# Prologue rows of 512 columns from split weights, pair-1 self features in the prologue, moved turns and values, later GpSimd work

## What was changed

- The narrow fp32 products of the prologue, with the weights as stationary operand and 42 or 40 columns, become products with the rows (high parts and rests side by side) stationary and 512 weight columns moving; the weights are split into high part and rest as for w1. The result has rows, and a small matmul with `adders` turns it and adds the two parts. The splits of w2 and wk lie in `t_hi` and `t_lo`, which are free until the folds.
- xT[1] is loaded in the prologue and `self_rows(1, 0)`, `self_rows(1, 1)` stand there; `value_rows()` comes behind the folds, `turn_edges(0)` ahead of them; pair 0 of the loop has no self features.
- In the loop `turned(2g-1)` stands within `logits(2g)`, and `values(g-1)` ahead of `logits(2g+1)`.
- VectorE's `edge_bias`, `edge_rows`, `edge_cap` stand at the head of a pair, six or five steps at once. GpSimd's `split_lo(g+1)` waits for the shift of tile 2g, `conditions` for that of tile 2g+1.

```diff
             pe.wait_ge(vcq2_ready, 2)
             for k in range(KC):
-                pe.wait_ge(w1_in[k], 16)
-                self20(k, w1_raw, 2 * KC)
-            pe.wait_ge(w1_lo_ready, KC)
+                pe.wait_ge(w1_hi_ready, k + 1)
+                pe.wait_ge(w1_lo_ready, k + 1)
+                both_parts(trP[0:2 * NV, 1, :], vcq2[:, k, :, :], w1_hi[:, k, :], w1_lo[:, k, :], k == 0, False)
             self_rows(0, 0)
             self_rows(0, 1)
...
+            self_rows(1, 0)
+            pe.wait_ge(adders_ready, len(adders))
+            pe.wait_ge(s20_copied, 1)
+            pe.wait_ge(z20_ready, 1)
+            for f in range(KC):
+                last = turn_and_add(trP[:, 0, f * 64:f * 64 + NV], rows_a[:, 0, f * P:(f + 1) * P], NV)
+            last.then_inc(s20T_done, 1)
+            pe.wait_ge(keys2_ready, 2)
             for d in range(ND):
-                pe.wait_ge(wk_in[d], 16)
-                for c in range(KC):
-                    n = d * KC + c
-                    for f in range(KC):
-                        last = mm(sP[1][:, 0, n * N20:(n + 1) * N20], wk_raw[:, d, f, c * P:(c + 1) * P], s20T[:, f, :],
-                                  n == 0 and f == 0, f == KC - 1)
+                for k in range(KC):
+                    pe.wait_ge(wk_hi_ready, d * KC + k + 1)
+                    pe.wait_ge(wk_lo_ready, d * KC + k + 1)
+                    last = both_parts(lgP[0:2 * N20, d, :], keys2[:, k, :, :], wk_hi[d][:, k, :], wk_lo[d][:, k, :],
+                                      k == 0, k == KC - 1)
+                last.then_inc(krow_done, 1)
+            self_rows(1, 1)
+            pe.wait_ge(krow_ready, ND)
...
+            for n in range(ND * KC):
+                last = turn_and_add(trP[:, 0, n * N20:(n + 1) * N20],
+                                    rows_a[0:2 * N20, n // KC, n % KC * P:(n % KC + 1) * P], N20)
...
+            value_rows()
             pe.wait_ge(fold_hi, NFOLD)
...
+            pe.wait_ge(v_ready, ND)
             for g in range(NSG):
-                logits(2 * g, 0, KC)
+                logits(2 * g, 0, 2)
+                if g >= 1:
+                    turned(2 * g - 1)
+                logits(2 * g, 2, KC)
                 if g == 0:
                     consts(1)
                 edges(2 * g)
                 if g >= 1:
-                    turned(2 * g - 1)
-                logits(2 * g + 1, 0, 2)
-                if g >= 1:
                     values(g - 1)
-                else:
-                    value_rows()
-                logits(2 * g + 1, 2, KC)
+                logits(2 * g + 1, 0, KC)
                 edges(2 * g + 1)
-                if g + 1 < NSG:
-                    if g == 0:
-                        pe.wait_ge(v_ready, ND)
+                if 1 <= g < NSG - 1:
                     self_rows(g + 1, 0)
+                if g == 0:
+                    pe.wait_ge(gc_ready, 2 * B)
                 turned(2 * g)
-                if g + 1 < NSG:
+                if 1 <= g < NSG - 1:
                     self_rows(g + 1, 1)
+                if g + 1 < NSG:
                     turn_edges(g + 1)
...
             for g in range(NSG):
                 n = g // 2 + 1
                 more = n < NGR
+                if more:
+                    edge_bias(n, *((0, 6) if g % 2 == 0 else (6, L)))
+                    if g % 2 == 1:
+                        edge_rows(n)
+                        edge_cap(n)
                 shift(2 * g)
-                if more:
-                    edge_bias(n, *((0, 3) if g % 2 == 0 else (6, 9)))
...
             for g in range(NSG):
-                if g + 1 < NSG:
+                if 1 <= g < NSG - 1:
+                    pool.wait_ge(shifted, 2 * g + 1)
                     split_lo(g + 1)
                 if g % 2 == 0 and g // 2 + 1 < NGR:
+                    pool.wait_ge(shifted, 2 * g + 2)
                     conditions(g // 2 + 1)
```

More of the change, by code:

```diff
@@ L80, in build, with in_t @@
         area_b = sb("area_b", [P, ND * KC * F])
[L81 to L86, removed]
+        wq_raw = area_b[:, :].rearrange("p (d c n) -> p d c n", d=ND, c=KC)
+        xT_0, xT_1, xn_0 = sb("xT_0", [P, KC, SN]), sb("xT_1", [P, KC, SN]), sb("xn_0", [P, 2, F])
+        xT_sb = [xT_0[:, :, :], xT_1[:, :, :], area_b[:, 0:KC * SN].rearrange("p (c n) -> p c n", c=KC)]
+        xn_sb = [xn_0[:, :, :], area_b[:, KC * SN:KC * SN + 2 * F].rearrange("p (k n) -> p k n", k=2)]
         area_c = sb("area_c", [P, ND * KC * F])
-        wq_raw = area_c[:, :].rearrange("p (d c n) -> p d c n", d=ND, c=KC)
+        wk_raw = area_c[:, :].rearrange("p (d c n) -> p d c n", d=ND, c=KC)
         wT = area_c[:, 0:NBLK * SN].rearrange("p (e n) -> p e n", e=NBLK)
         outb = area_c[:, NBLK * SN:NBLK * SN + 4 * F].rearrange("p (s r n) -> p s r n", s=2, r=2)
+        def in_t(t, part):
+            return t[:, :, :, :].rearrange("p b c n -> p (b c n)")[:, part * KC * F:(part + 1) * KC * F]\
+                .rearrange("p (c n) -> p c n", c=KC)
+        w2_hi, w2_lo = in_t(t_hi, 0), in_t(t_lo, 0)
+        wk_hi, wk_lo = (in_t(t_hi, 1), in_t(t_hi, 0)), (in_t(t_lo, 1), in_t(t_lo, 0))
         wo_raw = sb("wo_raw", [P, ND, KC, F])
@@ L121, in build @@
         vcq = sb("vcq", [P, 2 * KC, NV])
+        vcq2 = sb("vcq2", [P, 2 * KC, 2, NV], F32R)
+        keys2 = sb("keys2", [P, KC, 2, N20], F32R)
+        adders = {n: sb(f"adder{n}", [2 * n, n]) for n in (NV, N20)}
         z20 = sb("z20", [P, N20])
@@ L151, in build @@
             sem("vcq_zeroed"), sem("sum20_done"), sem("z20_ready"), sem("vcq_ready"))
-        w1_hi_ready, w1_lo_ready = sem("w1_hi_ready"), sem("w1_lo_ready")
+        w1_hi_ready, w1_lo_ready, vcq2_ready = sem("w1_hi_ready"), sem("w1_lo_ready"), sem("vcq2_ready")
+        w2_hi_ready, w2_lo_ready = sem("w2_hi_ready"), sem("w2_lo_ready")
+        wk_hi_ready, wk_lo_ready, adders_ready = sem("wk_hi_ready"), sem("wk_lo_ready"), sem("adders_ready")
+        s20_copied, s20T_done, keys2_ready = sem("s20_copied"), sem("s20T_done"), sem("keys2_ready")
+        krow_done, krow_ready = sem("krow_done"), sem("krow_ready")
         s20_done, s20T_ready, cst_ready, cst2_step = (
@@ L189, in _ @@
                     sp.dma_start(cols_sb[:, :], cols).then_inc(cols_in, 16)
-                if k == 1:
-                    sp.dma_start(xT_sb[0], xT[0]).then_inc(xT_in[0], 16)
+            sp.dma_start(xT_sb[0], xT[0]).then_inc(xT_in[0], 16)
             for k in range(KC):
                 sp.dma_start(w2_raw[:, k, :], w2T[k * P:(k + 1) * P, :]).then_inc(w2_in[k], 16)
+            sp.dma_start(xT_sb[1], xT[1]).then_inc(xT_in[1], 16)
+            for d in range(ND):
+                for k in range(KC):
+                    sp.dma_start(wk_raw[:, d, k, :], wkT[d, k * P:(k + 1) * P, :]).then_inc(wk_in[d * KC + k], 16)
             sp.dma_start(adj_sb[:, :, :, :], adj[0]).then_inc(adj_in, 16)
-            sp.dma_start(wk_raw[:, 0, :, :], wkT[0].rearrange("(c p) n -> p c n", p=P)).then_inc(wk_in[0], 16)
             sp.dma_start(xn_sb[0], xn[0]).then_inc(xn_in[0], 16)
-            sp.dma_start(wk_raw[:, 1, :, :], wkT[1].rearrange("(c p) n -> p c n", p=P)).then_inc(wk_in[1], 16)
             for c in CHUNKS:
@@ L211, in _ @@
             sp.dma_start(adj_sb[:, :, :, :], adj[1]).then_inc(adj_in, 16)
+            sp.wait_ge(fold_done, NFOLD)
+            sp.dma_start(xn_sb[1], xn[1]).then_inc(xn_in[1], 16)
             sp.dma_start(xT_sb[2], xT[2]).then_inc(xT_in[2], 16)
@@ L342, in value_rows, with both_parts, turn_and_add @@
             def value_rows():
-                pe.wait_ge(gc_ready, 2 * B)
                 for d in range(ND):
                     pe.wait_ge(wo_in[d], 16)
+                    pe.wait_ge(fold_hi, NFOLD - 3 + d)
+                    pe.wait_ge(fold_lo, NFOLD - 3 + d)
                     for c in range(KC):
-                        last = mm(sP[1][0:N20, d, :], s20T[:, c, :], wo_raw[:, d, c, :], c == 0, c == KC - 1)
+                        last = mm(foldP[d][0:N20, :], s20T[:, c, :], wo_raw[:, d, c, :], c == 0, c == KC - 1)
                     last.then_inc(v_done, 1)
+            def both_parts(o, a, b_hi, b_lo, start, stop):
+                mm(o, a, b_hi, start, False)
+                return mm(o, a, b_lo, False, stop)
+            def turn_and_add(o, rows, n):
+                return mm(o, rows, adders[n][:, :], True, True)
             pe.wait_ge(x20_in, 16)
@@ L367, in _ @@
             self_rows(0, 0)
             self_rows(0, 1)
-            pe.wait_ge(vcq_ready, 2)
+            pe.wait_ge(vcq2_ready, 4)
             for k in range(KC):
-                pe.wait_ge(w2_in[k], 16)
-                last = self20(KC + k, w2_raw, 2 * KC)
+                pe.wait_ge(w2_hi_ready, k + 1)
+                pe.wait_ge(w2_lo_ready, k + 1)
+                last = both_parts(trP[0:2 * NV, 1, :], vcq2[:, KC + k, :, :], w2_hi[:, k, :], w2_lo[:, k, :],
+                                  False, k == KC - 1)
@@ L394, in _ @@
```

(96 more changed lines are left out.)

61 lines of the change are left out of this document (21 added, 40 removed).

## The computation

```python
vcq = concatenate([v, where(v.sum(-1) == 0, 0, q)], -1)    # [2, 2048, 1024]
self_feat = vcq @ W_self.T + b_self
output = self_feat
for d in range(2):
    A = (adj if d == 0 else swapaxes(adj, 1, 2))[:, :, :20, :]       # [2, 2048, 20, 11]
    cond, vb = A.sum(-1), A @ w_bias + b_bias
    kv = self_feat[:, :20]
    qh = (self_feat @ Wq[d].T + bq[d]).reshape(B, N, 16, 32)
    kh = (kv @ Wk[d].T + bk[d]).reshape(B, 20, 16, 32)
    aff = where(cond > 0, einsum('bnhd,bmhd->bnhm', qh, kh) / sqrt(32), -9e15) + vb
    w = softmax(aff, -1)
    output += einsum('bnhf,hgf->bnhg', einsum('bnhm,bmf->bnhf', w, kv), Wout[d]) + bout[d]
return v + relu(output)
```

## The kernel as it stood

| | |
|---|---|
| median of 3 runs | 354.59 us |
| profiled execution, its own time | 355.63 us |
| its span in the trace | 353.5 us |
| mean granted TensorE clock | 0.955 |
| busy: PE / DVE / ACT / POOL | 329.2 / 271.3 / 130.3 / 88.4 us |

### Its profile

One profiled execution on the slowest core, in us unless ns is written; L12 is line 12 of the kernel. 1 busy time (PEld: TensorE's weight loads), 2 busy tenths in 40 slices (PEclk: granted clock), 3 DMA queues, 4 the chain that ended last, 5 costly groups with the idle time before them and its releaser, 6 DMA issues.

```text
span 353.5 us, 6813 instructions
## 1 busy us (share of the span) xinstructions
PE 329.2 (93%) x2684; PEld 303.0 (86%) x2684; DVE 271.3 (77%) x476; ACT 130.3 (37%) x251; POOL 88.4 (25%) x76
## 2 busy tenths in 40 slices
PE   6999899899999999999999999999999999999934
PEld 6999789659898989899999999999999898989832
DVE  2754383666899699969996999699969996988481
ACT  3120061416262626252626261625253525252311
POOL 4950000431025203420442043205220622020000
PEclk9995599999999999999999999999999999999985
DMA  6994420003341334313431345034503450301011
GB/s 214 403 387 179 180 103 0 3 16 122 106 178 59 121 116 167 121 59 121 164 139 43 121 162 173 6 121 163 178 2 121 162 180 3 119 2 61 0 59 61
DMA packets 15985, 41.48 MB, mean 117 GB/s; under 512 B 2481, under 2 KB 2641, under 8 KB 15954
## 3 DMA queue, kind: packets, MB, share of 16 engines
q1 hardware_dynamic: 15954, 41.05, 32.4%
HBM read 32.48 MB, written 8.39 MB: 116 GB/s over the span
## 4 chain that ended last, share of the span: by engine, by line
DVE 48%; PE 39%; issue 8%; ACT 2%; DMA 1%; SPq 1%; DVEq 0%; ACTq 0%
PE sP L256 17%; PE lgP L256 16%; DVE den L610 6%; DVE area_c L625 5%; DVE area_a L589 5%; DVE cap L565 5%; DVE mx L596 5%; DVE vb L544 4%; DVE sl L580 4%; DVE area_a L614 3%; DVE area_a L598 3%; PE trP L311 3%; DVE rden L612 3%; PE trP L256 3%; DVE vb L540 2%
## 5 line engine op out<-in xcount | busy, mean ns | idle before, releaser
L256 PE MATMUL sP<-xh,w_hi 128*128 128x256 f32 x256 | 74.8, 292 | 0.4 <-DVE w_lo L632 0.4
L256 PE MATMUL sP<-xl,w_hi 128*128 128x256 f32 x256 | 73.4, 287 | 0.0
L256 PE MATMUL sP<-xh,w_lo 128*128 128x256 f32 x256 | 73.3, 286 | 0.0
L256 PE MATMUL lgP<-t_hi,sh 128*128 128x320 f32 x256 | 63.9, 331 | 6.7 <-DVE area_a L589 4.9
L758 POOL TENSOR_TENSOR xl<-area_b,xh 128x1024 fp32r<-128x1024 f32 x10 | 24.1, 2411 | 151.0 <-ACT xh L442 151.0
L256 PE MATMUL lgP<-t_hi,sl 128*128 128x320 f32 x256 | 58.3, 309 | 0.0
L256 PE MATMUL lgP<-t_lo,sh 128*128 128x320 f32 x256 | 58.1, 308 | 0.0
L256 PEld LDWEIGHTS lgP<-t_hi,sh 128*128 128x128 f32 x256 | 40.6, 188 | 20.0 <-issue 10.1
L457 ACT ACTIVATE sh<-sP 128x512 fp32r<-128x512 f32 x32 | 19.1, 597 | 103.3 <-PE sP L256 103.3
L256 PEld LDWEIGHTS sP<-xh,w_hi 128*128 128x128 f32 x256 | 50.0, 195 | 0.6 <-DVE w_lo L632 0.6
L256 PEld LDWEIGHTS sP<-xl,w_hi 128*128 128x128 f32 x256 | 50.0, 195 | 0.0
(11 more groups left out here) (98 smaller groups left out, 481.3 us busy)
## 6 DMA issues: line engine op xcount, KB each, us to landing
out<-area_c SPq DMA_DIRECT2D x32, 256.0 KB, 2.4
adj_sb<-in_adj SPq DMA_DIRECT2D x8, 880.0 KB, 4.5
area_b<-in_xT SPq DMA_DIRECT2D x10, 512.0 KB, 4.1
xn<-in_xn SPq DMA_DIRECT2D x8, 512.0 KB, 5.7
area_b<-in_xn SPq DMA_DIRECT2D x8, 512.0 KB, 4.6
xT<-in_xT SPq DMA_DIRECT2D x6, 512.0 KB, 4.0
area_b<-in_wkT SPq DMA_DIRECT2D x2, 1024.0 KB, 10.8
area_c<-in_wq SPq DMA_DIRECT2D x8, 256.0 KB, 10.8
```

The costliest lines, as they stand in the source:

```text
L256: return nc.tensor.matmul(o, a, b, start=start, stop=stop, skip_group_check=True)
```

## Forecast, written ahead of the run

TensorE, busy for 93% of the span, was taken to bound the kernel. Sum: 354.6 - 7 (prologue) - 2 (value-row wait and clock) + 3 (pair 0) + 1.3 (loop), about 350 us; predicted 350.0 us, range 345.0 to 356.0.

## On the chip

New time over old: 1.0199, so slower.

The changed kernel takes 362.19 us (median of 4 runs, 359.31 to 363.31), the kernel before 355.1 us in the same session (353.71 to 356.45). The ratio is 1.0199, with a 95% interval of 1.0131 to 1.0267: it is slower, by about 7 us. (A fifth execution, of 363.73 us, is not in this median.)

What follows compares the result with a forecast made beforehand.

Steps and rivals of the forecast that it cites:

- the 4.6 us that I had forecast: Whole kernel: the forecast gain, from 354.6 us to about 350 us.
- 17.6 us of narrow products become 5.8 us plus 1.5 us of turns: Prologue: key product (13.9 us) and second half of self product (3.7 us) become 24 wide matmuls, 5.8 us, plus small turns.
- 3.5 us of waits for PSUM copies and splits: Prologue: the wide products add about 3.5 us of waits for ScalarE and VectorE, leaving about 7 us saved.
- 9 (7 and up to 2 for the clock): Prologue: about 7 us saved by the wide products, and 1 to 2 us perhaps given back by the clock.
- A clock that is up before the folds gives back 1 to 2 us: Prologue: TensorE's clock, up before the folds, may give back 1 to 2 us.
- Value rows behind the folds hide a wait of about 1 us: Prologue: value rows moved behind the folds cover a wait of about 1 us.
- Pair 0 costs 3 us: Pair 0, without its fillers: its turn and the next wait for VectorE's shift, exponential and weighting, together about 3 us.
- The loop comes out 1 to 2 us worse, from a wait of 0.4 us a pair for the late split: Loop: new waits in 14 pairs, 5.5 us, against most of 4.2 us of logits waits saved in eleven pairs.
- 5.3 and 4.9: Loop: xl is there 5.3 us after the edges; TensorE has 4.9 us of values and products to fill that time.
- The way to the other side that I named: Late GpSimd split costs 5.5 us and more; low clock doubles the prologue's 5.8 us pair-1 features: 357 us; slower chance 0.15.

## Review

### Why the prediction was wrong

I forecast 350.0 us, 345 to 356 and more likely faster; measured were 362.2 us against 355.1 us.

The main cause: the change made VectorE the bound of the prologue and of the start of pair 0, and put work that is needed late ahead of work that TensorE waits for. In the trace TensorE lost 8.3 us of busy time up to the third mask (VectorE's first pass over the logits of pair 1) and gained 14.9 us of idle time. With the same work in another order, on VectorE and GpSimd above all, the kernel took 354.5 us, 7.7 us less than the changed one and the same as before. In that run the first turn of the edges on TensorE, and its copy on ScalarE, moved along with the VectorE work that they wait for.

That order takes the loss away and still brings none of the 4.6 us that I had forecast: in its trace TensorE has 7.7 us less work to the third mask than in the kernel before and 10.5 us more idle time, 4.3 us of it for the low rest of x from GpSimd and 3.8 us at the edge turn of pair 0, where the self features no longer fill the wait.

By the medians, 2.7 us of the 7.7 belong to the six edge-bias steps ahead of the first mask (359.5 us with them behind it; the executions overlap with those of the changed kernel). The same edit was worth 5.3 us, clear of noise, in the kernel before with the loop part of the change (359.5 and 354.2 us). The other 5.0 us belong to the edge work ahead of the key blocks and to GpSimd's operations beside the key splits, which were moved together; how they share the 5.0 us was not measured. With GpSimd's operations moved alone the kernel was not faster (364.1 us): in its trace they slowed the edge bias instead, which still stood ahead of the key blocks.

Point by point:

- "17.6 us of narrow products become 5.8 us plus 1.5 us of turns." Right in kind. The wide products step every 0.23 us at the full clock, as reckoned, but 0.43 us at the low one, which held for half of the key product: they took 7.1 us, and the turns 2.8 us. Busy time to the third mask fell by 8.3 us, where 17.6 - 5.8 - 1.5 makes 10.3.
- "3.5 us of waits for PSUM copies and splits." This is the term that failed first. The waits ahead of the folds that were not there before are 4.5 us for the rest of x from GpSimd, 3.1 us for the key rows, 1.3 us for a split of w1, 0.9 us for the edge rows, and the 1.4 us before the folds grew to 2.2: 10.6 us together, while two waits of 0.4 us are gone. With this and with 2.5 us more of wait for the first mask, the kernel gained 1.3 us up to the first mask, less the work that moved there, where I had reckoned with 9 (7 and up to 2 for the clock). I had counted the matmuls of the change and not the new work of VectorE, twelve splits of 512 columns more (4.24, 4.85 and 4.18 us for four each), in an engine that had 47 us of work up to the third mask and now has 61. With the self features of pair 1 taken out of that stretch again, 5.8 us of matmuls, the start of the folds moved by less than half a microsecond.
- "A clock that is up before the folds gives back 1 to 2 us." The mean clock to the third mask rose only from 0.88 to 0.91: the long stretch at the low clock became several short ones, each after a wait. Whether this gave anything back was not tested.
- "Value rows behind the folds hide a wait of about 1 us." Right: the 1.1 us wait for `t_hi` is gone.
- "Pair 0 costs 3 us." This failed too. TensorE waits 4.1 us for the first mask, where it waited 1.6 us before, and 3.8 us at the edge turn of pair 0, 6.3 us more in all. And from the first to the third mask its mean clock was 0.81, where it had been 1.00; less the work that left it, this stretch took 7.9 us more, some 0.9 us of it a turn that moved into it. I had reckoned the idle time of a pair without filler, but not that the new order puts six bias steps (2.5 us) ahead of the very first shift, where no logits run that could hide them. Moving just these steps gave 2.7 us by the medians. Of the 3.8 us about 1.3 us are the flags, which VectorE worked beside a sum of GpSimd that the change releases at that very moment.
- "The loop comes out 1 to 2 us worse, from a wait of 0.4 us a pair for the late split." It did not: the waits ahead of the self rows are 1.6 us in eleven pairs at most. In one pair the edges of the first tile end at 95.3 us, the split at 98.01 + 2.41 = 100.42 us and the edges of the second tile at 100.40 us: both take 5.1 us, where I had reckoned 5.3 and 4.9. The loop part alone, with the bias of pair 0 left in place, takes 354.2 us against 354.8 us, which is not to be told from no change. In its trace it gains 1.1 us in pairs 1 to 14; most of the 1.7 us that the last pair gains and of the 1.5 us that pair 0 loses is one turn that moved across the marks.

The way to the other side that I named, a late split and the low clock over the self features, is not what happened: the split cost the loop nothing that shows, and the self features ran at the full clock in the trace (0.12 us a step).

The loss of 7.1 us is gone with the order of the work (its parts, 2.7 and 5.0 us, are differences of medians). The one trace of the changed kernel, of its quickest execution, shows 4.0 us. What the slower executions lost beyond it stays open; in the traces of three kernels with the same work from the folds to the first logits that stretch took 22.1 to 22.6 us at mean clocks of 0.87 to 0.89, in this one 21.1 us at 0.93.

### What to carry to other kernels

When matmuls are made cheaper by splitting their operands, count the splits on the engine that makes them, and draw up that engine's order to the point where TensorE needs it: saved busy time on an engine that then waits is worth nothing. Put work for later stages behind what releases the next stage, and check the first pass of a loop by itself, where an order that is hidden in all others may stand open. A filler moved into a wait is free only as long as the wait stays. Moving GpSimd's work off one VectorE operation helps only if it does not land on another that is also in the way.

### What the runs showed of the hardware

The length of a VectorE operation depended on what GpSimd did. The subtraction of the key rows took 1.88 us and ended at 31.40 us, GpSimd's sum at 31.22 us; with GpSimd at rest it took 0.33 us. The flags of pair 1, an operation of eight columns, show the same (start, us):

```profile
86.71 1.87 POOL L843 TENSOR_TENSOR sum<-adj_sb 128x800 int32<-128x800 int32 x1 [49.78 <-DVE area_a L653]
87.15 1.46 DVE L628 TENSOR_SCALAR vbn<-rowsum 128x8 f32<-128x8 f32 x1
...
88.71 0.40 PE L313 MATMUL trP<-ident,vbn 128*104 128x128 f32 x2 [3.78 <-DVE vbn L628]
```

They take about 0.16 us in nine of their 16 executions, with GpSimd at rest, and 1.46 to 1.52 us in the other seven, every second pair, where the same sum of GpSimd runs. Here they end with it (88.61 and 88.58 us), and about 1.3 us of TensorE's 3.8 us wait for them is this. The Trainium skill, page "SBUF — State Buffer", section "Who interferes with whom", says that a VectorE instruction with two SBUF inputs contends with a GpSimd instruction that reads SBUF, that one in a 2-port perf mode contends with GpSimd, and that there the second to issue blocks fully until the first ends. These traces agree in what they show: the subtraction has two SBUF inputs, and both long operations end within 0.2 us of GpSimd's; which mode the flags ran in no trace shows. A subtraction that reads one input from PSUM (`sl`, 128x512) took 0.68 us beside GpSimd's sum, at 86.55 us, and without it, at 104.78 us.

After the 4.1 us wait at the first mask the granted clock of TensorE fell to its lower level of 1.2 GHz from about 79.0 to 82.2 us, and the next logits stepped at 0.27 instead of 0.147 us; between 80 and 85 us the mean granted clock was 0.77. Twelve of them took 3.15 us where 1.76 us would do at the faster step, so this wait cost about 1.4 us more than its own length. But the low level did not go by the length of this wait alone: with the edge bias moved back the wait was 1.6 us, and the clock still fell (0.51 from 80 to 82 us), while it stayed at 1.00 in the kernel before behind a wait of the same 1.6 us.
